# Edge stage of a graph kernel: vector messages summed whole in two fp32 matmuls of 512 columns, and a bias matmul over 128 zero-padded rows

## The chip, the cores and the metric

One Trainium2 chip, of which the kernel uses one core. The time is device microseconds of one execution of the whole program. A chip's engines are named as in the profile: PE is TensorE's matmul and PEld its weight load, DVE is VectorE, ACT is ScalarE, POOL is GpSimd, SP is SyncE, which here only issues DMAs.

## What is computed

A graph has 1250 nodes with 512 features and 21250 edges. Two layers follow one another, each with a residual and a layer norm. The first is a three-layer mean aggregation with dense weights. The second, the edge stage's, is this, cut to what is not thrown away:

```python
xs = x[:, :C] @ (W_in2f_s / np.sqrt(C))                       # per node, C = F = 128
xv = einsum('nci,cf->nfi', x[:, C:].reshape(n, C, 3), W_in2f_v) / np.sqrt(C)
sj, vj = xs[idx_j], xv[idx_j]                                 # gathered per edge
Yv = Y1_SCALE * r_ij / norm(r_ij)                             # direction, 3 numbers per edge
h = shifted_softplus(f_ij @ Wf1 + bf1)                        # 20 -> 128 features per edge
W = (h @ Wf2 + bf2) * rcut_ij[:, None]                        # filters, 4 x 128 of them are used
m_s  = stack([sj * Y0, einsum('efi,ei->ef', vj, Yv) / sqrt(3)]) * W[two of four]
m_va = sj[:, :, None] * Yv[:, None, :] * W[third]             # 3 x 128 per edge
m_vb = vj * Y0 * W[fourth]                                    # 3 x 128 per edge
agg = segment_sum([m_s, m_va, m_vb], idx_i, n)                # 8 x 128 sums per node
```

then two small dense layers per node, and the residual and the norm. All is float32.

## The kernel before

The program has three parts in time: edges are sorted into slots by the block of 128 nodes that they belong to; the mean aggregation runs as dense matmuls; and the edge stage runs over the sorted slots. The slots are T = 204 tiles of 128 edges, in G = 51 groups of GT = 4 tiles; all edges of a group belong to one block of nodes. `over_groups` unrolls the first two and the last three groups and loops over the rest in pairs (h is 0 or 1).

For each tile n = 4g + k the engines do this, each in the order of its own program, tied by semaphores:

- **POOL** gathers the tile's node rows for the next group by an indirect DMA (`gather`, L458). It also makes vb_lo = vb - vb_hi (L479, in float32r, 128x384), and once in a group two more subtractions, `split_features` (L485) and `split_hidden` (L493, 128x512), which gives the filter network's low part `hid[:, h, 1]`.
- **PE** in `weights` makes the four filters of a tile, 128 edges x 512, in one PSUM bank: the bias first (L1370, a bf16 matmul that contracts 3 rows of ones with the bias split into three bf16 parts), then three float32r matmuls of 512 columns (L1372: high x high, high x low, low x high). In `sums` it adds the tile's messages to the group's sums, 128 nodes x 1024 in two PSUM banks, by a one-hot matrix `hot` (edges x own node). A float32 matmul is written as one call and shows as two records of MATMUL and two of LDWEIGHTS.
- **DVE** in `messages` makes the messages (L1089, L1094, L1097, L1100, L1103 for `hot`, L1106). L1094 and L1100 have both tensor inputs in SBUF (`rows` and `dots`); L1089, L1097 and L1106 have one in PSUM. Once in a group come `finish_hidden` (L1067) and `add_sums` (L1116), which adds the two banks to `agg`.
- **ACT** starts the dot product (L726), makes vb_hi, vb rounded to float32r (L733), and the three parts of m_va (L735, in `direct`), and works on the next groups' filter network.

A tile's 8 sums of 128 columns are laid out as: columns 1 to 4 of `msg` (m_s's two and m_va's first two) in one bank; m_va's third in 128 columns of the second bank, and the three of m_vb in the other 384, as vb_hi and vb_lo:

```python
mm(ps[:, bank, :], own.bitcast(F32), msg[:, k, 1:5, :], ...)              # L1385, fp32, 512
mm(ps[:, bank + 1, 0:P], own.bitcast(F32), msg[:, k, 5, :], ...)          # L1387, fp32, 128
mm(ps[:, bank + 1, P:], own, vb_hi[:, k, :, :], ...)                      # L1389, fp32r, 384
pe.wait_ge(s["vb_lo"], n + 1)
mm(ps[:, bank + 1, P:], own, vb_lo[:, k, :, :], ...)                      # L1391, fp32r, 384
```

PE's order within tile n's step (`edge_group`) is: once in a group four transposes (L1356, before k = 2) or the filter network's first matmul (L1364, before k = 3); a wait until DVE has finished all of tile n; `weights` of tile n + 2; `sums` of tile n - 1. DVE's `messages` of tile n waits for `weights` of tile n, for the gathered rows, for the sums of tile n - 4 (four buffers of `msg`, `vb`, `hot`), for ACT's m_va parts of tile n - 4, for vb_lo of tile n - 4, and, ahead of L1094, for ACT's L726.

Ahead of the stage DVE prepares the weights; the bias is loaded by a DMA (L397) that repeats 512 numbers over 3 partitions, and split and picked with `sel3`, a 3 x 3 identity (L1043 to L1054). ACT waits for that DMA before it stages the first features.

Of the kernel before, what the change touches and what calls it, by code (L numbers as in the profile page):

```python
# [15 lines left out]
P = 128  # L16
# [12 lines left out]
M_SCALED, M_SA, M_SB, M_VA, M_ALL = 0, 1, 2, 3, 6  # L29
# [26 lines left out]
def gnn_resnorm(nc, x, src, dst, edge_f, edge_r, edge_w, ws_self, ws_neigh, bs,  # L56
# [21 lines left out]
    with ExitStack() as ctx:  # L78
# [6 lines left out]
        def at(offset, name, shape, dt=F32):  # L85
# [13 lines left out]
        bf_raw = tmp[0:3, 0, 0, :]  # L99
        bf_perm = tmp[0:3, 0, 1, :].rearrange("p (j f) -> p j f", j=4)  # L100
        bf_rest = tmp[0:3, 1, :, :]
        ones3 = sb("ones3", [3, P], BF16)
        sel3 = sb("sel3", [3, 3])
# [119 lines left out]
        bf3 = at(o + 7168, "bf3", [3, 4 * P], BF16)  # L223
        bf_part = at(o + 8192, "bf_part", [3, 2, 4 * P], BF16)
# [23 lines left out]
        vb = at(o, "vb", [P, 4, 3, P])  # L248
        vb_hi = at(o + 48 * P, "vb_hi", [P, 4, 3, P], F32R)
        vb_lo = at(o + 96 * P, "vb_lo", [P, 4, 3, P], F32R)  # L250
        o += 144 * P
        hot = at(o, "hot", [P, 4, P], F32R)
        o += 16 * P
        dots = x_in[:, :, 0:3 * P].rearrange("p u (i f) -> p u i f", i=3)
        msg = at(R_G + 4 * T * REC, "msg", [P, 4, M_ALL, P])
        assert 4 * T * REC + 16 * M_ALL * P <= 8 * NB * D
# [23 lines left out]
            "hid_abs", "hid_exp", "hid_ln", "hid_done", "w_ready", "msg_ready", "dot_step", "dot_begun", "act_turns", "hid_full", "hid_hi", "vb_hi", "vb_lo", "rec_hi",  # L280
# [58 lines left out]
        def _(sp):  # L339
# [57 lines left out]
            sp.dma_start(bf_raw, bf2[0:4 * P].rearrange("(a f) -> a f", a=1).to_broadcast([3, 4 * P])  # L397
# [13 lines left out]
        def _(pool):  # L411
# [51 lines left out]
            def edge_group(g, h):  # L463


                left = G - 1 - g if isinstance(g, int) else G
                if left >= 1:
                    copy_index(g + 1, 1 - h)
                for k in range(GT):
                    n = g * GT + k  # L470
                    if left >= 1:
                        gather(1 - h, k)
                    if k == 1 and left >= 2:

                        pool.wait_ge(s["rec_hi"], 2 * (g + 2) + 1)
                        split_features(g + 2)
                    pool.wait_ge(s["vb_hi"], n + 1)
                    atleast(pool, s["edges_summed"], n - 3)
                    pool.tensor_tensor(vb_lo[:, k, :, :], vb[:, k, :, :], vb_hi[:, k, :, :].bitcast(F32),  # L479
                                       ALU.subtract).then_inc(s["vb_lo"], 1)  # L480
                    if k == 1 and left >= 1:
                        split_hidden(g + 1, 1 - h)
# [29 lines left out]
        def _(act):  # L512
# [290 lines left out]
        def _(dve):  # L803
# [5 lines left out]
            v.memset(ones3[:, :], 1.0).then_inc(s["zeroed"], 1)  # L809
# [267 lines left out]
            def messages(g, h, k):  # L1077
# [5 lines left out]
                atleast(dve, s["vb_lo"], n - 3)  # L1083
# [13 lines left out]
                v.scalar_tensor_tensor(out=vb[:, k, :, :], in0=w[:, 3:4, :].to_broadcast([P, 3, P]), scalar=cutoff,  # L1097
# [71 lines left out]
        def _(pe):  # L1169
# [196 lines left out]
            def weights(g, h, k):  # L1366

                if k == 0:
                    pe.wait_ge(s["hid_done"], g + 1)
                mm(ps[:, 2 + k % 2, :], ones3[:, :], bf3[:, :], start=True, stop=False)  # L1370
                for j, (h_part, w_part) in enumerate(split):
                    last = mm(ps[:, 2 + k % 2, :], hid[:, h, h_part, k * P:(k + 1) * P], WF[:, w_part, :, :],  # L1372
                              start=False, stop=(j == 2))
                last.then_inc(s["w_ready"], 1)

            def sums(g, h, k):

                n = g * GT + k
                pe.wait_ge(s["va_ready"], 3 * n + 3)
                if k == 0:  # L1380
                    atleast(pe, s["agg_added"], g - 1)
                first, last_k = k == 0, k == GT - 1
                bank = 4 + 2 * h
                own = hot[:, k, :]
                mm(ps[:, bank, :], own.bitcast(F32), msg[:, k, 1:5, :], start=first, stop=last_k)  # L1385

                mm(ps[:, bank + 1, 0:P], own.bitcast(F32), msg[:, k, 5, :], start=first, stop=last_k,  # L1387
                   skip_group_check=True)
                mm(ps[:, bank + 1, P:], own, vb_hi[:, k, :, :], start=False, stop=False, skip_group_check=True)  # L1389
# [98 lines left out]
```

## Time and profile before

| | |
|---|---|
| median of the runs | 1331.84 us (3 runs, 1330.37 to 1336.43) |
| the profiled execution | 1332.73 us |
| its span, first to last instruction | 1331.0 us |
| mean granted TensorE clock | 0.974 of full speed |
| PE busy, share of the span | 1172.6 us, 88% |
| DVE busy | 1037.4 us, 78% |
| ACT busy | 803.3 us, 60% |
| POOL busy | 729.1 us, 55% |
| edge stage, first filter matmul to last add | 636.7 to 1279.3 us of the span |

Busy times are sums of the records' durations; on one engine neighbouring records overlap a little, so how long a piece of work holds an engine is best read from the start of one record to the start of the next. "Idle before" is the engine's idle time ahead of such instructions, with what ended it. The granted clock is given in tenths of full speed, which is 2.4 GHz.

### The profile page before, as it was taken

Reading aid. Unit: us, or ns where it says so; the run is one execution under the profiler, and the core shown is the slowest. Engines: PE = TensorE matmul, PEld = TensorE weight load, DVE = VectorE, ACT = ScalarE, POOL = GpSimd, SP = SyncE. Lnnn points to the kernel's source line nnn. Section 1 sums busy time; section 2 is a strip of 40 time slices with the busy share of each in tenths; the row PEclk is TensorE's granted clock in tenths of the full one; section 3 lists DMA queues with packets and bytes.
Section 4 is the critical chain, followed back from the end, with each engine's and each line's share of the span. In section 5 each row is a group of like instructions: output and inputs, shape, how many; then the busy total and the mean of one; then the engine's idle time right before and its main releaser. Section 6 shows DMA issues by size and latency. Waiting matters only on the chain.

```text
span 1331.0 us, 22533 instructions
## 1 busy us (share of the span) xinstructions
PE 1172.6 (88%) x5110; PEld 778.4 (58%) x5135; DVE 1037.4 (78%) x2397; ACT 803.3 (60%) x1885; POOL 729.1 (55%) x751
## 2 busy tenths in 40 slices
PE   1888788888999998996899999999989999999986
PEld 0555444445877887886555555555555555555564
DVE  9999887775342223345899999999999999999955
ACT  4455477776122113004688888888878888888754
POOL 2677788880000000002777877877877877877810
PEclk9999899999999999998799999999999999999998
DMA  7221111110001001105323222222222222222302
GB/s 251 60 63 12 13 11 11 10 11 5 31 10 63 1 1 41 33 15 206 94 80 87 85 80 87 86 79 87 87 77 84 82 88 82 84 87 85 84 6 78
DMA packets 38581, 84.36 MB, mean 63 GB/s; under 512 B 9024, under 2 KB 15496, under 8 KB 38275
## 3 DMA queue, kind: packets, MB, share of 16 engines
q0 software_dynamic: 21760, 56.41, 15.7%
q1 hardware_dynamic: 16768, 27.25, 6.1%
q8 instruction: 33, 0.54, 0.2%
q14 instruction: 20, 0.16, 0.0%
HBM read 72.19 MB, written 11.24 MB: 63 GB/s over the span
## 4 chain that ended last, share of the span: by engine, by line
PE 38%; DVE 32%; issue 12%; ACT 9%; DVEq 4%; ACTq 1%; POOL 1%; DMA 0%
PE ps L1298 11%; DVE x_in L1094 10%; PE ps L1191 8%; ACT msg L735 8%; PE ps L1262 8%; DVE vb L1097 5%; DVE spread L903 5%; DVE msg L1089 3%; DVE x_in L1100 2%; PE ps L1267 2%; PE ps L1210 2%; PE ps L1182 1%; DVE oh_dst L962 1%; DVE lo_hot L900 1%; DVEq L299 1%
## 5 line engine op out<-in xcount | busy, mean ns | idle before, releaser
L479 POOL TENSOR_TENSOR vb_lo<-vb,vb_hi 128x384 fp32r<-128x384 f32 x204 | 206.1, 1010 | 62.3 <-ACT vb_hi L733 61.2
L458 POOL DMA_INDIRECT rows<-node_rows,gather_idx x204 | 199.2, 976 | 68.1 <-POOL gather_idx L453 37.8
L1385 PE MATMUL ps<-msg,hot 128*128 128x512 f32 x408 | 210.0, 596 | 0.2 <-DVE msg L1106 0.2
L1372 PE MATMUL ps<-WF,hid 128*128 128x512 f32 x612 | 199.6, 435 | 0.0
L735 ACT ACTIVATE msg<-msg,rec 128x128 f32<-128x128 f32 x612 | 198.2, 386 | 0.0
L497 POOL MEMSET agg<- 128x5120 f32 x1 | 4.4, 4365 | 301.6 <-PE ps L1191 301.6
L733 ACT ACTIVATE vb_hi<-vb 128x384 fp32r<-128x384 f32 x204 | 106.4, 521 | 102.0 <-DVE vb L1097 99.2
L1298 PE MATMUL ps<-GN,AT_r 128*128 128x512 f32 x600 | 155.2, 409 | 3.4 <-DVE GN L886 3.4
L962 DVE TENSOR_SCALAR oh_dst<-iota_n,dst 128x1280 bf16<-128x1280 int16 x204 | 121.0, 614 | 33.0 <-PE ps L1267 32.7
L1094 DVE SCALAR_TENSOR_TENSOR x_in<-rows,rec,x_in 128x128 f32<-128x128 f32 x204 | 144.2, 707 | 0.0
L1262 PE MATMUL ps<-oh_dst,oh_own 128*128 128x512 bf16 (+1 forms) x588 | 119.6, 347 | 22.6 <-issue 11.2
L444 POOL DMA_INDIRECT edge_slots<-erec_b,row_i x96 | 122.0, 1270 | 29.3 <-issue 29.3
L1387 PEld LDWEIGHTS ps<-msg,hot 128*128 128x128 f32 x408 | 77.8, 191 | 99.0 <-issue 99.0
L1372 PEld LDWEIGHTS ps<-WF,hid 128*128 128x128 f32 x612 | 100.5, 191 | 56.3 <-issue 47.3
L1298 PEld LDWEIGHTS ps<-GN,AT_r 128*128 128x128 f32 x600 | 112.2, 190 | 27.4 <-issue 4.3
L1370 PE MATMUL ps<-bf,ones 3*128 3x512 bf16 x204 | 79.6, 390 | 52.9 <-DVE msg L1106 46.1
L1097 DVE SCALAR_TENSOR_TENSOR vb<-ps,rec,rows 128x384 f32<-128x384 f32 x204 | 123.4, 605 | 0.0
L1100 DVE SCALAR_TENSOR_TENSOR x_in<-rows,rec,x_in 128x128 f32<-128x128 f32 x204 | 116.4, 570 | 0.0
L1089 DVE SCALAR_TENSOR_TENSOR msg<-ps,rec,rows 128x256 f32<-128x256 f32 x204 | 97.3, 477 | 10.0 <-PE ps L1372 4.0
L444 POOL DMA_INDIRECT edge_slots<-tmp,row_i x64 | 77.3, 1208 | 49.4 <-DMA edge_slots<-pads 30.2
L903 DVE TENSOR_SCALAR spread<-iota_n,key 125x204 f16<-125x204 int16 x340 | 102.6, 392 | 0.0
L1262 PEld LDWEIGHTS ps<-oh_dst,oh_own 128*128 128x128 bf16 x612 | 56.0, 98 | 78.5 <-DVE oh_dst L962 28.0
(220 smaller groups left out, 2328.4 us busy)
## 6 DMA issues: line engine op xcount, KB each, us to landing
x_in<-in_x SPq DMA_DIRECT2D x18, 256.0 KB, 5.2
edge_slots<-pads SPq DMA_DIRECT2D x12, 272.0 KB, 6.9
rec<-edge_slots SPq DMA_DIRECT2D x1, 3264.0 KB
rows<-node_rows,gather_idx POOLq DMA_INDIRECT x204, 3.4
raw<-in_L_gnn_Ws_neigh SPq DMA_DIRECT2D x3, 1024.0 KB, 6.9
node_rows<-TAB SPq DMA_DIRECT2D x10, 256.0 KB, 2.6
out<-X SPq DMA_DIRECT2D x9, 256.0 KB
raw<-in_L_gnn_Ws_self SPq DMA_DIRECT2D x2, 1024.0 KB, 5.2
```

Of the source, the lines that this page charges most:

```text
L444: pool.indirect_dma_start(out=slots[:, :], out_offset=bass.IndirectOffsetOnAxis(ap=row_i[:, t:t + 1], axis=0), in_=pieces[i][:, t - a, :], ...
L458: pool.indirect_dma_start(out=rows[:, h, k, :], out_offset=None, in_=table[:, :], in_offset=bass.IndirectOffsetOnAxis(ap=gather_idx[:, h, ...
L479: pool.tensor_tensor(vb_lo[:, k, :, :], vb[:, k, :, :], vb_hi[:, k, :, :].bitcast(F32), ALU.subtract).then_inc(s["vb_lo"], 1)
L735: act.activation(msg[:, k, M_VA + i, :], msg[:, k, M_SCALED, :], ACT.Copy, scale=rec[:, bass.ds(n * REC + C_DIR + i, 1)]).then_inc(s["va_r ...
L903: v.tensor_scalar(spread[:, t % RING, u, :], iota_n[0:EP, 0:T], hi1[:, t:t + 1], value[:, t:t + 1], ALU.is_equal, ALU.mult).then_inc(s["sp ...
L1094: v.scalar_tensor_tensor(out=dots[:, k, 1, :], in0=r[:, 2, :], scalar=y(1), in1=dots[:, k, 0, :], op0=ALU.mult, op1=ALU.add).then_inc(s["d ...
L1097: v.scalar_tensor_tensor(out=vb[:, k, :, :], in0=w[:, 3:4, :].to_broadcast([P, 3, P]), scalar=cutoff, in1=r[:, 1:4, :], op0=ALU.mult, op1= ...
L1100: v.scalar_tensor_tensor(out=dots[:, k, 2, :], in0=r[:, 3, :], scalar=y(2), in1=dots[:, k, 1, :], op0=ALU.mult, op1=ALU.add).then_inc(s["d ...
L1262: mm(psf[:, 1536 * h + a:1536 * h + z], oh_own[:, h, k, :], oh_dst[:, h * GT + k, a:z], start=(k == 0), stop=False)
L1298: last = mm(ps[:, bank, :], AT_r[:, j, b * P:(b + 1) * P], GN[:, part, j, :], start=(part == 0 and j == 0), stop=(part == 1 and j == NB - 1))
L1372: last = mm(ps[:, 2 + k % 2, :], hid[:, h, h_part, k * P:(k + 1) * P], WF[:, w_part, :, :], start=False, stop=(j == 2))
L1385: mm(ps[:, bank, :], own.bitcast(F32), msg[:, k, 1:5, :], start=first, stop=last_k)
```

## The change

The vector messages m_vb go into `msg` in float32 like all others (three more slots, M_VB = 6 to 8), and the sums of a tile are two float32 matmuls of 512 columns. vb_hi and vb_lo, with ACT's and POOL's instructions that made them and the semaphores between, are gone. `hot` is float32. ACT's `direct` waits for DVE's first message instruction of the tile instead of the second. The bias operands have 128 rows, of which rows 3 to 127 of `bf3` are zero: `ones_bf` is 128 x 128, `sel3` is 128 x 3, and the DMA and DVE's preparation cover 128 partitions.

```diff
-        vb = at(o, "vb", [P, 4, 3, P])
-        vb_hi = at(o + 48 * P, "vb_hi", [P, 4, 3, P], F32R)
-        vb_lo = at(o + 96 * P, "vb_lo", [P, 4, 3, P], F32R)
-        hot = at(o, "hot", [P, 4, P], F32R)
+        msg = at(o, "msg", [P, 4, M_ALL, P])
+        hot = at(o, "hot", [P, 4, P])
...
-            sp.dma_start(bf_raw, bf2[0:4 * P].rearrange("(a f) -> a f", a=1).to_broadcast([3, 4 * P])
+            sp.dma_start(bf_raw, bf2[0:4 * P].rearrange("(a f) -> a f", a=1).to_broadcast([P, 4 * P])
...
-                    pool.wait_ge(s["vb_hi"], n + 1)
-                    atleast(pool, s["edges_summed"], n - 3)
-                    pool.tensor_tensor(vb_lo[:, k, :, :], vb[:, k, :, :], vb_hi[:, k, :, :].bitcast(F32),
-                                       ALU.subtract).then_inc(s["vb_lo"], 1)
...
-                act.wait_ge(s["msg_ready"], 4 * n + 2)
-                act.activation(vb_hi[:, k, :, :], vb[:, k, :, :], ACT.Copy).then_inc(s["vb_hi"], 1)
+                act.wait_ge(s["msg_ready"], 4 * n + 1)
+                act.sem_inc(s["act_turns"], 1)
...
-                atleast(dve, s["vb_lo"], n - 3)
...
-                v.scalar_tensor_tensor(out=vb[:, k, :, :], in0=w[:, 3:4, :].to_broadcast([P, 3, P]), scalar=cutoff,
+                v.scalar_tensor_tensor(out=msg[:, k, M_VB:M_VB + 3, :], in0=w[:, 3:4, :].to_broadcast([P, 3, P]), scalar=cutoff,
...
-                mm(ps[:, 2 + k % 2, :], ones3[:, :], bf3[:, :], start=True, stop=False)
+                mm(ps[:, 2 + k % 2, :], ones_bf[:, :], bf3[:, :], start=True, stop=False)
...
-                mm(ps[:, bank, :], own.bitcast(F32), msg[:, k, 1:5, :], start=first, stop=last_k)
-
-                mm(ps[:, bank + 1, 0:P], own.bitcast(F32), msg[:, k, 5, :], start=first, stop=last_k,
-                   skip_group_check=True)
-                mm(ps[:, bank + 1, P:], own, vb_hi[:, k, :, :], start=False, stop=False, skip_group_check=True)
-                pe.wait_ge(s["vb_lo"], n + 1)
-                mm(ps[:, bank + 1, P:], own, vb_lo[:, k, :, :], start=False, stop=last_k,
-                   skip_group_check=True).then_inc(s["edges_summed"], 1)
+                mm(ps[:, bank, :], own, msg[:, k, M_SA:M_SA + 4, :], start=first, stop=last_k)
+                mm(ps[:, bank + 1, :], own, msg[:, k, M_SA + 4:M_ALL, :], start=first, stop=last_k
+                   ).then_inc(s["edges_summed"], 1)
```

## Rows read from the trace of the kernel before

**Rows 1.** The page's first two parts: busy times, and the granted TensorE clock in tenths, 40 slices.

```profile
PE 1172.6 (88%) x5110; PEld 778.4 (58%) x5135; DVE 1037.4 (78%) x2397; ACT 803.3 (60%) x1885; POOL 729.1 (55%) x751
...
PEclk9999899999999999998799999999999999999998
```

**Rows 2.** The chain that ended last, in order of time: start, us, what.

```profile
742.64 1.10 DVE x_in L1094
...
966.85 1.10 DVE x_in L1094
```

**Rows 3.** Groups by line, 740 to 980 us: shapes, count, busy us, mean ns, idle before.

```profile
L479 POOL TENSOR_TENSOR vb_lo<-vb,vb_hi 128x384 fp32r<-128x384 f32 x78 | 78.7, 1009 | 20.2 <-ACT vb_hi L733 19.8
...
L1094 DVE SCALAR_TENSOR_TENSOR x_in<-rows,rec,x_in 128x128 f32<-128x128 f32 x78 | 54.2, 695 | 0.0
...
L1100 DVE SCALAR_TENSOR_TENSOR x_in<-rows,rec,x_in 128x128 f32<-128x128 f32 x77 | 44.0, 572 | 0.0
...
L1370 PE MATMUL ps<-bf,ones 3*128 3x512 bf16 x77 | 29.6, 385 | 20.3 <-DVE msg L1106 18.0
```

**Rows 4.** Timeline of DVE, one group: start, us, line, operation, out<-in, shapes.

```profile
1004.94 0.34 DVE L1094 SCALAR_TENSOR_TENSOR x_in<-rows,rec,x_in 128x128 f32<-128x128 f32 x1
...
1008.13 0.57 DVE L1100 SCALAR_TENSOR_TENSOR x_in<-rows,rec,x_in 128x128 f32<-128x128 f32 x1
...
1010.87 1.06 DVE L1100 SCALAR_TENSOR_TENSOR x_in<-rows,rec,x_in 128x128 f32<-128x128 f32 x1
...
1012.84 1.26 DVE L1094 SCALAR_TENSOR_TENSOR x_in<-rows,rec,x_in 128x128 f32<-128x128 f32 x1
```

**Rows 5.** Timeline of POOL in the same group.

```profile
1007.68 0.97 POOL L458 DMA_INDIRECT rows<-node_rows,gather_idx  x1
...
1010.50 1.27 POOL L493 TENSOR_TENSOR hid<-h_full,hid 128x512 fp32r<-128x512 f32 x1 [0.26 <-ACT hid L715]
...
1012.92 1.02 POOL L479 TENSOR_TENSOR vb_lo<-vb,vb_hi 128x384 fp32r<-128x384 f32 x1
```

**Rows 6.** Timeline of PE in the same group.

```profile
1006.58 0.39 PE L1370 MATMUL ps<-bf,ones 3*128 3x512 bf16 x1 [1.08 <-DVE msg L1106]
...
1007.70 1.02 PE L1385 MATMUL ps<-msg,hot 128*128 128x512 f32 x2
1008.56 0.38 PE L1387 MATMUL ps<-msg,hot 128*128 128x128 f32 x2
...
1009.23 0.39 PE L1370 MATMUL ps<-bf,ones 3*128 3x512 bf16 x1
...
1011.78 0.60 PE L1356 MATMUL ps<-ident,rec_f 128*128 128x128 f32 x4
1012.50 0.39 PE L1370 MATMUL ps<-bf,ones 3*128 3x512 bf16 x1
...
1015.40 0.39 PE L1370 MATMUL ps<-bf,ones 3*128 3x512 bf16 x1
```

**Rows 7.** Timeline of PE in two earlier stages, counts (300 us) and dense layers (371 us).

```profile
299.63 0.49 PE L1262 MATMUL ps<-oh_dst,oh_own 128*128 128x512 bf16 x2
299.87 0.82 PE L1267 MATMUL ps<-AT_r,ident_r 128*128 x3
300.54 2.34 PE L1262 MATMUL ps<-oh_dst,oh_own 128*128 128x512 bf16 x12
...
370.93 0.60 PE L1182 MATMUL ps<-ident,tmp 128*128 128x128 f32 x4
371.29 0.25 PE L1296 MATMUL ps<-ones_r,AT_r 128*128 128x2 f32 x1
```

**Rows 8.** Timeline of DVE before the stage, and the chain's row of its first bias.

```profile
616.93 0.23 DVE L1043 TENSOR_SCALAR wf_scaled<-wf_raw 128x128 f32<-128x128 f32 x1 [1.30 <-DMA tmp<-in_L_gnn_bf]
...
623.86 0.69 DVE L1061 TENSOR_TENSOR WF<-wf_scaled,WF 128x512 fp32r<-128x512 f32 x1
...
636.69 0.58 PE ps L1370
```

More of the change, by code:

```diff
@@ L25 @@
 NF = C_ONE + 1
-M_SCALED, M_SA, M_SB, M_VA, M_ALL = 0, 1, 2, 3, 6
+M_SCALED, M_SA, M_SB, M_VA, M_VB, M_ALL = 0, 1, 2, 3, 6, 9
 N_SUMS = 8
@@ L98, in gnn_resnorm @@
         tmp = sb("tmp", [P, 2, 2, D])
[L99 to L103, printed above, removed]
+        bf_raw = tmp[:, 0, 0, :]
+        bf_perm = tmp[:, 0, 1, :].rearrange("p (j f) -> p j f", j=4)
+        bf_rest = tmp[:, 1, :, :]
+        ones_bf = sb("ones_bf", [P, P], BF16)
+        sel3 = sb("sel3", [P, 3])
         ident = sb("ident", [P, P])
@@ L222, in gnn_resnorm @@
         W2 = at(o + 6144, "W2", [P, 2, P])
-        bf3 = at(o + 7168, "bf3", [3, 4 * P], BF16)
-        bf_part = at(o + 8192, "bf_part", [3, 2, 4 * P], BF16)
+        bf3 = at(o + 7168, "bf3", [P, 4 * P], BF16)
+        bf_part = at(o + 8192, "bf_part", [P, 2, 4 * P], BF16)
         rec = at(R_G, "rec", [P, T * REC])
@@ L246, in gnn_resnorm @@
         assert o <= R_HT + 4 * K * NP
-        vb = at(o, "vb", [P, 4, 3, P])
-        vb_hi = at(o + 48 * P, "vb_hi", [P, 4, 3, P], F32R)
-        vb_lo = at(o + 96 * P, "vb_lo", [P, 4, 3, P], F32R)
-        o += 144 * P
-        hot = at(o, "hot", [P, 4, P], F32R)
+        msg = at(o, "msg", [P, 4, M_ALL, P])
+        o += 16 * M_ALL * P
+        hot = at(o, "hot", [P, 4, P])
         o += 16 * P
         dots = x_in[:, :, 0:3 * P].rearrange("p u (i f) -> p u i f", i=3)
-        msg = at(R_G + 4 * T * REC, "msg", [P, 4, M_ALL, P])
-        assert 4 * T * REC + 16 * M_ALL * P <= 8 * NB * D
         assert o <= R_G
@@ L279, in gnn_resnorm @@
             "table_written", "prep", "staged_f", "f_turned", "ft_copied", "hid_ready", "turns", "pe_turns",
-            "hid_abs", "hid_exp", "hid_ln", "hid_done", "w_ready", "msg_ready", "dot_step", "dot_begun", "act_turns", "hid_full", "hid_hi", "vb_hi", "vb_lo", "rec_hi",
+            "hid_abs", "hid_exp", "hid_ln", "hid_done", "w_ready", "msg_ready", "dot_step", "dot_begun", "act_turns", "hid_full", "hid_hi", "rec_hi",
             "va_ready", "edges_summed", "agg_added", "agg_zeroed", "filter_prep", "idx_copied",
@@ L469, in edge_group @@
                 for k in range(GT):
-                    n = g * GT + k
                     if left >= 1:
@@ L808, in _ @@
             v.memset(half[:, :], 0.5).then_inc(s["zeroed"], 1)
-            v.memset(ones3[:, :], 1.0).then_inc(s["zeroed"], 1)
+            v.memset(ones_bf[:, :], 1.0).then_inc(s["zeroed"], 1)
             v.memset(bucket_end[:, 0:1], 0.0).then_inc(s["zeroed"], 1)
```

## Prediction

> **What bounds the kernel now.** I read the page first. TensorE is the busiest engine over the whole span, but that is an average over stages; its clock is granted nearly in full all along [rows 1]. The chain of waits gives the edge stage's beat: the same kind of DVE instruction stands on it at 742.64 and at 966.85 us, nine pairs of groups later [rows 2]. That is 24.91 us for a pair and 12.46 us for a group of four tiles; 51 groups make nearly all of the stage's 643 us. Since the stage repeats itself 51 times, what the change is worth is read from one group: which engine has no gap in it.
>
> The groups by line in an even stretch, 740 to 980 us (19.3 groups), show that TensorE does have gaps: it stood idle ahead of the bias matmul for 20.3 us, 1.05 us in a group, waiting for DVE's last message [rows 3]. So TensorE needs 12.46 - 1.05 = 11.4 us for a group, and DVE is what it waits for. The timeline of DVE says why DVE takes so long. An undisturbed L1094 or L1100 takes 0.34 us; others take 0.57, 1.06 and 1.26 [rows 4]. Beside each long one stands a POOL instruction: L1094 at 1012.84 beside vb_lo (L479) at 1012.92, L1100 at 1010.87 inside POOL's L493, L1100 at 1008.13 beside a gather's issue [rows 4, 5]. Both DVE lines have two inputs in SBUF, and the long ones end about when POOL's subtraction does. Over the stretch L1094 has a mean of 0.695 and L1100 of 0.572 [rows 3], so DVE loses (0.695 - 0.34 + 0.572 - 0.34) x 4 = 2.35 us in a group to this. Without it DVE needs 12.46 - 2.35 = 10.1 us.
>
> The Trainium skill (SBUF — State Buffer) gives this as a rule: VectorE and GpSimd share a port pair as an exclusive lock, and a VectorE instruction with two SBUF inputs blocks against a GpSimd one that reads SBUF. The trace agrees, with 0.34 against 1.26 us.
>
> **The change part by part, in microseconds for a group.**
>
> *POOL.* Four vb_lo of 1.01 go [rows 3]. POOL was not the bound; the gain is DVE's. What remains there against DVE: one L493, which made an L1100 take 1.06 instead of 0.34, 0.72 [rows 4, 5]; gathers, 0.57 - 0.34 = 0.23 at a hit, and I count one, as POOL has no vb_lo to pace it and issues gathers early; L485, of which I allow the same 0.23. DVE then needs 10.1 + 0.72 + 0.23 = 11.05, or 11.3 with L485. At the worst all four gathers hit (0.92), L485 twice that of one (0.46), L493 as before: 12.2. At best only L493 hits: 10.8. `hot` as float32 and L1097's new target change no shape; I cost them at nothing.
>
> *ACT.* Four roundings go, and `direct` starts earlier. ACT waited for DVE before and had slack, so this is worth nothing by itself; it only brings m_va earlier.
>
> *TensorE, bias and filters.* With 3 rows, bias and three filter matmuls, 4 x 512 = 2048 columns, take from 1006.58 to 1007.70, 1.12 [rows 6]. The count stage has a stretch with 128 rows throughout and the same change of type: bf16 of 512 and 256 columns, then L1267 with 512, 512 and 256, again 2048 columns, from 299.63 to 300.54, 0.91 [rows 7]. The 0.21 between them is a gap behind the 3-row matmul, and 128 rows take it away. I take 0.91. If row count means nothing here, it stays 1.12.
>
> *TensorE, sums.* Before, 1007.70 to 1009.23, 1.53; one fp32 pass of 512 columns takes (1008.56 - 1007.70) / 2 = 0.43 [rows 6]. After, four passes, 1.72. Of the 1.53, the two big passes are 0.86, the two of 128 columns a quarter of that, 0.21, and two float32r ones of 384 columns at 0.91 / 2048 a column are 0.34: 1.41. So about 0.11 was a gap ahead of the 3-row bias, which goes too.
>
> *TensorE, once a group.* Four transposes ahead of a 3-row bias hold it from 1011.78 to 1012.50, 0.72; four others ahead of full rows 0.36 to the start of the next kind of matmul [rows 6, 7], which itself begins some 0.1 late at that record: I take 0.45. L1364's 512 columns are 0.23.
>
> Sum for TensorE: 4 x (0.91 + 1.72) + 0.45 + 0.23 = 11.2. As a check, the same sum for before: 2.65 + 3.27 + 2.90 + 2.65, from the starts of L1370 at 1006.58, 1009.23, 1012.50 and 1015.40 [rows 6], is 11.47, close to the 11.4 above. So the extra passes (+0.19 a tile net) and the lost gaps (-0.21 a tile, and the transposes' 0.27) cancel: TensorE ends where it was, at 11.2 to 11.4, and what is won is its waiting.
>
> The Trainium skill (TensorEngine Tiling (Array Packing), Key Properties) has a rule for the gap: a change of tiling mode drains TensorE. Taken alone it gives what the rows give, full rows in place of a few save the drain. Another page of the Trainium skill (TensorE: Matmul & The Clock Gate, LDWEIGHTS) speaks against the padding: a weight load with few rows takes as long as one with 128, as columns alone count. By that alone the padding buys nothing, and TensorE stays with its gaps, the slower rival below.
>
> *Preparation.* The bias DMA writes 128 partitions instead of 3. DVE waited for it until 616.93 and ended its preparation at 624.55; the first bias matmul comes at 636.69 [rows 8]. 12 us of cover: nothing. DVE's preparation has the same elements per partition, so it costs the same.
>
> *What is coupled.* `weights` of tile n + 2 waits for DVE's tile n, and DVE's tile n + 2 for those filters. With TensorE at 2.63 a tile, DVE gets its filters about 1.2 after the step's start (0.91 and some 0.3 for the end and the semaphore), works 11.05 / 4 = 2.8, and is done at 4.0, while TensorE wants it at 5.26. A slack of 1.3 us takes up most bursts (`add_sums`, L1067, a blocked L1100), not all. Filters of the next group also need DVE, ACT and POOL in turn (L1067, rounding, L493 of 1.27 [rows 5]), some 2.9 us, beside TensorE's 2.63 + 0.45: covered by 0.2.
>
> **The forecast.** TensorE 11.2 and DVE 11.05 to 11.3 are nearly level, and two level engines wait for each other a little: 11.4 us for a group, where 0.1 to 0.2 is my allowance for that. The stage wins 12.46 - 11.4 = 1.06, times 51 groups 54 us. From the profiled execution, 1332.7 us (span 1331.0 and 1.7 around it), that is 1278.7; the median of the runs before is 0.9 lower: **1278 us**. Its own range: 11.2 to 11.6 a group, 1267 to 1288.
>
> **The rivals.**
>
> - *DVE stays the bound by POOL's other work* (11.6 to 12.2 a group; 11.9 gives 1332.7 - 0.56 x 51 = 1304 us). For it: POOL's L493 and gathers remain, and they now fall wherever POOL is free. Against: their prices in the rows are small, and vb_lo was the one that came four times. 1288 to 1320. Chance 0.15.
> - *The gap does not depend on rows, so TensorE becomes the bound, and slower than before.* Place: behind and ahead of each bias matmul. Price: 0.21 and 0.11 at each of four tiles and 0.27 at the transposes; 11.2 + 4 x 0.21 + 3 x 0.11 + 0.27 = 12.65, 0.19 over the present beat, 1332 + 0.19 x 51 = 1342 us. It decides from the point where gaps pass 12.46 - 11.2 = 1.26 us a group. The rule on LDWEIGHTS named above leads here. Against: the weight load waited only around the 3-row matmul, and the count stage has no such gap. Chance 0.05.
> - *The change does not help DVE*: the long L1094 have another cause than vb_lo, or the filter network's chain through three engines takes the place of the wait. Beat 12.3 to 12.5, 1324 to 1334 us. Against: lengths and ends match POOL's. Chance 0.05.
> - *Cheaper than the sum*: neither level engine waits, and DVE's stalls shrink so far that TensorE sets 11.1 or less, 1332 - 1.36 x 51 = 1263 us or a little more. Chance 0.05.
>
> The forecast holds 0.70. Range 1264 to 1304: it takes in the forecast, most of the cheap side and half of the first rival. A measurement of this kernel can tell about 0.5% from no change, here 6.7 us. Faster by more than that are the forecast, the first and the last rival: 0.91 with a sliver of the third; same 0.03; slower 0.06.
>
> **What would show it.** Right: L1094's mean falls from 0.695 to 0.34 to 0.45; L1100 keeps one long one in a group; L1370 to L1385 takes 0.91 to 0.95; sums take 1.72; DVE now has idle time ahead of L1089, ended by TensorE's L1372, and TensorE's idle ahead of L1370 falls below 0.3 a group. Wrong: the weight load of L1372 still waits 0.2 behind the bias; L1094 stays long beside gathers or L485; ahead of L1370 stands POOL's L493 as releaser. The prediction would fail most by TensorE's sum, since it is made of two pieces that cancel: 0.1 us more at each tile is 20 us.

## The result, and the profile after

The changed kernel takes 1264.95 us in the median of 4 runs (1262.11 to 1266.9); the kernel before took 1332.54 in the median of its 4 beside them. The ratio is 0.947, 95% interval 0.945 to 0.950: 5.3% faster. The two medians differ by 67.6 us, where 54 were forecast. The median itself lies just inside the range of 1264 to 1304; by the ratio, on the old median of 1331.84, it is 1262 us, just under its low end.

The page's busy times, the granted clock, and who ended the chain:

```profile
PE 1159.4 (92%) x4726; PEld 745.4 (59%) x4727; DVE 958.2 (76%) x2397; ACT 700.8 (55%) x1681; POOL 526.2 (42%) x547
...
PEclk9998989999999999999889999999999999999988
...
PE 84%; DVE 10%; issue 2%; ACT 1%; POOL 0%; DMA 0%; DVEq 0%; ACTq 0%
```

The kernel before, the shares of its chain:

```profile
PE 38%; DVE 32%; issue 12%; ACT 9%; DVEq 4%; ACTq 1%; POOL 1%; DMA 0%
```

Answering to [rows 1]: the clock is as before, and TensorE's share of the chain of waits has gone from 38% to 84%. Below, the groups by line of 740 to 980 us, the view of [rows 3]. L1079, L1084, L1087, L1090, L1093 and L1096 are the old L1089 to L1106; L1360 is the bias, L1362 the filters, L1375 and L1376 the sums; L454, L476 and L484 on POOL are the gather and the two subtractions that remain (L458, L485, L493 before).

```profile
L1093 DVE TENSOR_SCALAR hot<-iota_n,own 128x128 f32<-128x128 int16 x86 | 46.7, 543 | 0.0
L1079 DVE SCALAR_TENSOR_TENSOR msg<-ps,rec,rows 128x256 f32<-128x256 f32 x86 | 41.1, 478 | 7.9 <-PE ps L1362 6.8
...
L1360 PE MATMUL ps<-bf,ones_bf 128*128 128x512 bf16 x86 | 32.9, 382 | 0.0
...
L1084 DVE SCALAR_TENSOR_TENSOR x_in<-rows,rec,x_in 128x128 f32<-128x128 f32 x86 | 29.2, 339 | 0.0
L1090 DVE SCALAR_TENSOR_TENSOR x_in<-rows,rec,x_in 128x128 f32<-128x128 f32 x86 | 29.1, 339 | 0.0
```

In the same 240 us there are 86 tiles instead of 77. TensorE's idle time ahead of the bias is 0.0 where it was 20.3 [rows 3]; DVE now has idle time ahead of its first message instruction, ended by TensorE's filters. Both lines that POOL used to block have a mean of 339 ns, where they had 695 and 572 [rows 3]. But L1093, the one-hot, has a mean of 543.

The timeline of TensorE over one group answers to [rows 6]:

```profile
1034.13 0.38 PE L1360 MATMUL ps<-bf,ones_bf 128*128 128x512 bf16 x1
1034.16 1.04 PE L1362 MATMUL ps<-WF,hid 128*128 128x512 f32 x3
1035.04 1.02 PE L1375 MATMUL ps<-msg,hot 128*128 128x512 f32 x2
1035.90 1.02 PE L1376 MATMUL ps<-msg,hot 128*128 128x512 f32 x2
1036.76 0.60 PE L1346 MATMUL ps<-ident,rec_f 128*128 128x128 f32 x4
1037.19 0.38 PE L1360 MATMUL ps<-bf,ones_bf 128*128 128x512 bf16 x1
...
1040.06 0.39 PE L1360 MATMUL ps<-bf,ones_bf 128*128 128x512 bf16 x1
...
1042.70 0.38 PE L1360 MATMUL ps<-bf,ones_bf 128*128 128x512 bf16 x1
...
1045.33 0.38 PE L1360 MATMUL ps<-bf,ones_bf 128*128 128x512 bf16 x1
```

Bias and filters take 1035.04 - 1034.13 = 0.91, the sums 1.72, the transposes 0.43, and a group 1045.33 - 1034.13 = 11.20 us without a hole in it. The first filter matmul's record begins 0.03 after the bias's, where before it began 0.31 after.

DVE and POOL at the group's slow place, which answers to [rows 4, 5]:

```profile
1034.12 0.34 DVE L1090 SCALAR_TENSOR_TENSOR x_in<-rows,rec,x_in 128x128 f32<-128x128 f32 x1
1034.38 1.32 DVE L1093 TENSOR_SCALAR hot<-iota_n,own 128x128 f32<-128x128 int16 x1
1035.61 0.33 DVE L1096 SCALAR_TENSOR_TENSOR msg<-x_in,rec,ps 128x128 f32<-128x128 f32 x1
```

```profile
1034.27 1.34 POOL L484 TENSOR_TENSOR hid<-h_full,hid 128x512 fp32r<-128x512 f32 x1 [1.43 <-ACT hid L706]
```

The one-hot is made in 0.28 us elsewhere. Here it takes 1.32 and ends 0.1 after POOL's L484: one blocked instruction of some 1.05 us a group is left, and it is now L1093, which has one tensor input.

By beat I mean from here on a group's time in the loop, half the median distance between DVE's adds two groups apart. It is 12.46 us before and 11.19 after.

### The profile page after: what moved, and what is told of

Its sections match the earlier page's. It is cut to its first block, busy times and chain, and to the rows that moved or that the text cites. A ratio compares the mean times of both kernels' runs of the same rounds, so it can differ in the third digit from the quotient of the medians.

```text
span 1264.0 us, 20923 instructions
## 1 busy us (share of the span) xinstructions
PE 1159.4 (92%) x4726; PEld 745.4 (59%) x4727; DVE 958.2 (76%) x2397; ACT 700.8 (55%) x1681; POOL 526.2 (42%) x547
## 3 DMA queue, kind: packets, MB, share of 16 engines
HBM read 72.45 MB, written 11.24 MB: 66 GB/s over the span
## 4 chain that ended last, share of the span: by engine, by line
PE 84%; DVE 10%; issue 2%; ACT 1%; POOL 0%; DMA 0%; DVEq 0%; ACTq 0%
PE ps L1375 14%; PE ps L1376 14%; PE ps L1288 12%; PE ps L1362 11%; PE ps L1252 9%; PE ps L1181 9%; DVE spread L894 5%; PE ps L1360 4%; PE ps L1257 2%; PE ps L1200 2%; PE ps L1346 2%; PE ps L1172 1%; PE ps L1354 1%; PE ps L1417 1%; DVE lo_hot L891 1%
## 5 line engine op out<-in xcount | busy, mean ns | idle before, releaser
L454 POOL DMA_INDIRECT rows<-node_rows,gather_idx x204 | 198.7, 974 | 83.1 <-POOL gather_idx L449 38.6
L1362 PE MATMUL ps<-WF,hid 128*128 128x512 f32 x612 | 215.3, 460 | 0.0
L1376 PE MATMUL ps<-msg,hot 128*128 128x512 f32 x408 | 208.3, 592 | 0.0
L1375 PE MATMUL ps<-msg,hot 128*128 128x512 f32 x408 | 208.1, 591 | 0.0
L726 ACT ACTIVATE msg<-msg,rec 128x128 f32<-128x128 f32 x612 | 198.2, 387 | 8.3 <-DVE msg L1079 8.2
L1362 PEld LDWEIGHTS ps<-WF,hid 128*128 128x128 f32 x612 | 117.7, 192 | 48.5 <-issue 33.8
L1376 PEld LDWEIGHTS ps<-msg,hot 128*128 128x128 f32 x408 | 77.2, 189 | 97.8 <-issue 97.8
L1288 PEld LDWEIGHTS ps<-GN,AT_r 128*128 128x128 f32 x600 | 111.2, 188 | 27.1 <-issue 4.3
L1087 DVE SCALAR_TENSOR_TENSOR msg<-ps,rec,rows 128x384 f32<-128x384 f32 x204 | 124.0, 608 | 0.0
L1079 DVE SCALAR_TENSOR_TENSOR msg<-ps,rec,rows 128x256 f32<-128x256 f32 x204 | 97.5, 478 | 21.2 <-PE ps L1362 18.6
L1093 DVE TENSOR_SCALAR hot<-iota_n,own 128x128 f32<-128x128 int16 x204 | 104.7, 513 | 0.0
L484 POOL TENSOR_TENSOR hid<-h_full,hid 128x512 fp32r<-128x512 f32 x51 | 66.9, 1312 | 77.1 <-ACT hid L706 77.1
L977 DVE SCALAR_TENSOR_TENSOR tmp<-ps,inv_deg,bias 128x512 f32<-128x512 f32 x30 | 22.5, 751 | 91.0 <-PE ps L1181 90.7
L605 ACT ACTIVATE AT_r<-ps 128x1280 f32 x51 | 63.1, 1238 | 46.0 <-PE ps L1257 46.0
```

The source lines that it names most:

```text
L454: pool.indirect_dma_start(out=rows[:, h, k, :], out_offset=None, in_=table[:, :], in_offset=bass.IndirectOffsetOnAxis(ap=gather_idx[:, h, ...
L1087: v.scalar_tensor_tensor(out=msg[:, k, M_VB:M_VB + 3, :], in0=w[:, 3:4, :].to_broadcast([P, 3, P]), scalar=cutoff, in1=r[:, 1:4, :], op0=A ...
L1288: last = mm(ps[:, bank, :], AT_r[:, j, b * P:(b + 1) * P], GN[:, part, j, :], start=(part == 0 and j == 0), stop=(part == 1 and j == NB - 1))
L1375: mm(ps[:, bank, :], own, msg[:, k, M_SA:M_SA + 4, :], start=first, stop=last_k)
L1376: mm(ps[:, bank + 1, :], own, msg[:, k, M_SA + 4:M_ALL, :], start=first, stop=last_k).then_inc(s["edges_summed"], 1)
```

## The experiments

Theory A, as I held it when I read the result: TensorE alone sets the changed kernel's beat, and DVE is free just because of what POOL no longer does. Theory C is the prediction's: two level engines that wait for each other. Each kernel was timed against the kernel before (1331.8 to 1334.6 us in the median, in the four sets). "Changed" in a diff is the changed kernel.

### The two halves of the change by themselves

The messages whole, but the bias over 3 rows:

```diff
-                mm(ps[:, 2 + k % 2, :], ones_bf[:, :], bf3[:, :], start=True, stop=False)
+                mm(ps[:, 2 + k % 2, :], ones_bf[0:3, :], bf3[0:3, :], start=True, stop=False)
```

> The changed kernel with the bias matmul contracting 3 rows again (the same operands, rows 0 to 2); the vector messages stay whole. Theory A (the gap around the 3-row matmul is real and TensorE alone sets the changed kernel's beat, 11.16 us a group): 0.21 behind and 0.11 ahead of each bias and 0.27 at the transposes come back, 4 x 0.21 + 3 x 0.11 + 0.27 = 1.44 us a group, 73 us in all: about 1338 us, slower than the kernel before. Theory B (rows do not matter, the gain is all from POOL's and ACT's work taken away): 1265 us, as the changed kernel. If only the gap behind the bias is real: 0.84 a group, 1308 us.

Measured 1326.31 us, ratio 0.995 (0.994 to 0.997), beat 12.37. The timeline of its TensorE:

```profile
1034.15 0.39 PE L1360 MATMUL ps<-bf,ones_bf 3*128 3x512 bf16 x1
1034.47 0.96 PE L1362 MATMUL ps<-WF,hid 128*128 128x512 f32 x3
1035.27 1.02 PE L1375 MATMUL ps<-msg,hot 128*128 128x512 f32 x2
1036.12 1.02 PE L1376 MATMUL ps<-msg,hot 128*128 128x512 f32 x2
1037.08 0.38 PE L1360 MATMUL ps<-bf,ones_bf 3*128 3x512 bf16 x1
```

Bias and filters are back at 1.12, and from L1376 to the next bias it is 0.96 instead of 0.86. So the gaps are real, 0.20 behind and 0.10 ahead of every bias: 11.19 + 4 x 0.30 = 12.39, beside the 12.37 measured. TensorE alone bounds this kernel: it has no idle time in 740 to 980 us, and DVE has 32.1 us ahead of its first message instruction. The 0.27 that I had put on the transposes was too much: there too it is 0.10.

The other half, the kernel before with 128 rows:

```diff
-                mm(ps[:, 2 + k % 2, :], ones3[:, :], bf3[:, :], start=True, stop=False)
+                mm(ps[:, 2 + k % 2, :], ones_bf[:, :], bf3[:, :], start=True, stop=False)
```

(with the preparation of the change.)

> The kernel before with the 128-row bias alone; the messages still split. Theory A: DVE stays the bound at 12.46 us a group, TensorE only waits longer ahead of the bias: within 0.5% of 1332 us, and the idle time ahead of L1370 grows from 1.05 to about 2.4 us a group. Rival (the loop through TensorE's filters to DVE also costs something before): 0.2 to 0.6 us a group faster, 1302 to 1322 us.

Measured 1332.5 us, ratio 1.000 (0.999 to 1.001), beat 12.45. DVE was the bound, and TensorE only got more to wait, as its row of the groups by line, 740 to 980 us, shows:

```profile
L1370 PE MATMUL ps<-bf,ones_bf 128*128 128x512 bf16 x58 | 22.6, 390 | 28.7 <-DVE msg L1106 27.4
```

I had expected TensorE's waiting to grow to 2.4 us a group. These 28.7 us are 1.5, and with the 5.4 that the same view has ahead of the filters (L1372) 1.8. The column counts from the modelled end of the record before, which is late. From start to start, against the same steps where nothing is waited for, it is 2.4.

So one half gives 0.5%, the other nothing, and both together 5.3%: each took away the cost of one engine while the other stood at nearly the same beat.

### Is TensorE the only bound of the changed kernel?

The bias matmul twice:

```diff
+                mm(ps[:, 2 + k % 2, :], ones_bf[:, :], bf3[:, :], start=True, stop=True)
                 mm(ps[:, 2 + k % 2, :], ones_bf[:, :], bf3[:, :], start=True, stop=False)
```

> The changed kernel with the bias matmul issued twice (the second overwrites the first). Theory A (TensorE alone sets the beat): 512 columns at 0.215 us four times a group, 0.86 us, 44 us in all: 1309 us, and no idle TensorE. Theory C (the two engines are level, and some of the beat is DVE's, as the prediction had it): less than 35 us, under 1300 us.

Measured 1310.07 us, beat 12.06 = 11.19 + 4 x 0.216: the whole added work shows, 45 us. Theory C would have hidden some of it.

One more instruction a tile on DVE:

```diff
+                v.scalar_tensor_tensor(out=idle_out[:, k, :], in0=w[:, 3, :], scalar=cutoff,
+                                       in1=r[:, 1, :], op0=ALU.mult, op1=ALU.mult)
```

> The changed kernel with one more DVE instruction per tile: a message instruction of 128 columns with one input in PSUM, into a place that nobody reads; some 0.26 us from start to start, 1.04 us a group. How far is DVE below TensorE in the changed kernel? In its profile DVE is idle ahead of L1079 for 7.9 us in 240 (21.5 groups), 0.37 us a group. Theory A (TensorE alone bounds, DVE has just that much to spare): DVE becomes the bound and the beat grows by 0.67 us, 1299 us. Theory C (level engines wait for each other, nothing to spare): by the whole 1.04 us, 1318 us. Theory D (DVE is far below): 1265 us.

Measured 1278.09 us, ratio 0.958 (0.955 to 0.962), beat 11.39: neither 1265 nor 1299. DVE got 1.04 us a group more and the beat grew by 0.2. The 0.37 us of idle time was not all that DVE had to spare, because the price of the block is elastic. In this kernel POOL's subtraction meets another instruction later in its run, L1093 (here the old L1090), with a mean of 456 instead of 339 ns. Four times the difference is 0.47, so the block costs some 0.45 us a group instead of 1.05. That and the 0.37 leave 0.1 of growth to expect; why it is 0.2 is not shown. The groups by line of this kernel, 760 to 980 us:

```profile
L1080 DVE SCALAR_TENSOR_TENSOR msg<-ps,rec,rows 128x256 f32<-128x256 f32 x78 | 37.3, 479 | 1.0
L1093 DVE SCALAR_TENSOR_TENSOR x_in<-rows,rec,x_in 128x128 f32<-128x128 f32 x77 | 35.1, 456 | 0.0
```

DVE has 1.0 us of idle time left ahead of its first message instruction in these 220 us, so DVE now sets the beat, 11.39, and TensorE, which needs 11.19, waits for it ahead of the bias.

POOL's L484 cut from 512 to 32 columns:

```diff
+                c = GSZ if isinstance(g, int) and g < 2 else 32
-                pool.tensor_tensor(hid[:, h, 1, :], h_full, hid[:, h, 0, :].bitcast(F32), ALU.subtract
+                pool.tensor_tensor(hid[:, h, 1, 0:c], h_full[:, 0:c], hid[:, h, 0, 0:c].bitcast(F32), ALU.subtract
```

> The changed kernel with POOL's other subtraction, L484 of the filter network's low part, cut from 512 to 32 columns after the first two groups (the low part of the other columns is then that of an earlier group). In the changed kernel the DVE instruction for hot stands behind L484 for 1.05 us in every group. Theory A (TensorE alone bounds; DVE's stall is covered by the filters made ahead): within 0.5% of 1265 us although DVE gets 1 us a group back. Theory C (level engines wait for each other): 0.1 to 0.3 us a group faster, 1250 to 1259 us.

Measured 1264.47 us, ratio 0.949 (0.945 to 0.952) beside the changed kernel's 0.947 (0.945 to 0.950), beat 11.19. DVE's rows of the groups by line, 740 to 980 us, show that it did get its microsecond back, and turned it into waiting (L1094 is the one-hot here):

```profile
L1080 DVE SCALAR_TENSOR_TENSOR msg<-ps,rec,rows 128x256 f32<-128x256 f32 x86 | 41.6, 483 | 26.4 <-ACT msg L727 12.2 <-PE ps L1363 12.0
...
L1094 DVE TENSOR_SCALAR hot<-iota_n,own 128x128 f32<-128x128 int16 x86 | 24.3, 283 | 0.0
```

Idle 26.4 us instead of 7.9, the one-hot 283 ns instead of 543, and not a tile more in 240 us. Theory C is out for this order of the queues: at some 11.1 us of DVE (measured below) beside 11.19, TensorE did not wait.

### Where does the cover come from?

TensorE's order within a step turned round:

```diff
+                    if k >= 1:
+                        sums(g, h, k - 1)
+                    elif not (isinstance(g, int) and g == 0):
+                        sums(g - 1, 1 - h, GT - 1)
                     if k + 2 < GT:
                         weights(g, h, k + 2)
                     elif left >= 1:
                         weights(g + 1, 1 - h, k + 2 - GT)
-                    if k >= 1:
...
```

> The changed kernel with TensorE's order within a step turned round: after its wait for DVE's tile n it adds the messages of tile n - 1 first (1.72 us) and then makes the filters of tile n + 2. The work of each engine is the same, the slack between them is not: the filters come 2.9 us after the step's start instead of 1.2, DVE needs some 2.8, and TensorE asks for the result 5.26 us after the start. Theory A (there is no mutual waiting in the changed kernel because of this slack of 1.3 us): with the slack gone the two wait for each other, 11.6 to 12.6 us a group, 1286 to 1336 us. Theory E (engines this level do not wait for each other in any case): 1265 us.

Measured 1290.35 us, ratio 0.968 (0.965 to 0.970), beat 11.72. The same instructions cost 0.53 us a group more once the filters are made last. TensorE and DVE of this kernel:

```profile
1034.89 1.05 PE L1362 MATMUL ps<-WF,hid 128*128 128x512 f32 x3
...
1037.50 0.38 PE L1360 MATMUL ps<-bf,ones_bf 128*128 128x512 bf16 x1
...
1038.74 1.10 PE L1375 MATMUL ps<-msg,hot 128*128 128x512 f32 x2 [0.16 <-issue]
```

```profile
1036.28 0.48 DVE L1079 SCALAR_TENSOR_TENSOR msg<-ps,rec,rows 128x256 f32<-128x256 f32 x1 [0.77 <-ACT msg L726]
...
1038.16 0.33 DVE L1096 SCALAR_TENSOR_TENSOR msg<-x_in,rec,ps 128x128 f32<-128x128 f32 x1
```

DVE begins the tile 0.34 after the end of its filters (1035.94). The view names ACT's L726, but by the program this instruction needs ACT's parts of four tiles earlier only, so I read it as the wait for the filters. TensorE begins the next sums 0.25 after DVE's L1096 ends (1038.49), 1.24 after the bias instead of 0.91. Each waits for the other: this is the mutual waiting that I had forecast, and the slack in the changed kernel's order is what kept it away.

### Was it POOL's subtraction that held DVE?

Left on POOL in the changed kernel, with the message waits as before:

```diff
+                    pool.wait_ge(s["msg_ready"], 4 * n + 2)
+                    pool.tensor_tensor(idle_out[:, k, :, :], msg[:, k, M_VB:M_ALL, :], msg[:, k, M_VB:M_ALL, :],
+                                       ALU.subtract).then_inc(s["vb_lo"], 1)
```

> The changed kernel with one subtraction of 128x384 per tile left on POOL (it subtracts the vector messages from themselves into a place that nobody reads); DVE waits for it four tiles later as before, TensorE does not. Theory A with the shared port (POOL's two-input reads block DVE's two-input instructions): L1084 and L1090 take up to 1.26 us again, DVE needs 10.8 + 1.4 to 2.3 = 12.2 to 13.1 us a group and is the bound: 1318 to 1335 us. Rival (the DVE stalls were not from that subtraction): 1265 us with L1084 and L1090 at 0.34 us.

Measured 1365.76 us, ratio 1.025, beat 13.16: the right bound, just over the 13.1 us a group that I had allowed. That I wrote 1335 us for it was a slip of the sum: 13.1 on the changed kernel's 11.19 is 97 us more, 1362. Three lines are blocked now, the one-hot (L1099 here) most of all, as the groups by line of DVE show, 740 to 980 us:

```profile
L1099 DVE TENSOR_SCALAR hot<-iota_n,own 128x128 f32<-128x128 int16 x73 | 59.4, 813 | 0.0
...
L1090 DVE SCALAR_TENSOR_TENSOR x_in<-rows,rec,x_in 128x128 f32<-128x128 f32 x72 | 40.4, 561 | 0.0
L1096 DVE SCALAR_TENSOR_TENSOR x_in<-rows,rec,x_in 128x128 f32<-128x128 f32 x73 | 37.5, 513 | 0.0
```

The other way round, the kernel before with the subtraction cut to 3 x 8 columns after the first group:

```diff
-                    pool.tensor_tensor(vb_lo[:, k, :, :], vb[:, k, :, :], vb_hi[:, k, :, :].bitcast(F32),
+                    c = P if isinstance(g, int) and g == 0 else 8
+                    pool.tensor_tensor(vb_lo[:, k, :, 0:c], vb[:, k, :, 0:c], vb_hi[:, k, :, 0:c].bitcast(F32),
```

> The kernel before with POOL's subtraction vb_lo cut, after the first group, from 3 x 128 columns to 3 x 8 (the low parts of the other columns stay those of the first group, so the sums are a little off); matmuls, waits and the 3-row bias as before. Theory A: the long L1094 and L1100 go but for L493's, DVE needs 11.1 us a group, and TensorE's 11.4 us of the kernel before become the bound: 12.46 - 11.4 = 1.06 us a group less, 1278 us. Rival (the DVE stalls come from POOL's other work or from having a POOL instruction at all): over 1310 us.

Measured 1270.81 us, ratio 0.954 (0.951 to 0.956), beat 11.24. Making one POOL instruction a quarter as long gains nearly as much as the whole change. It also corrects a reading of mine: TensorE's need in the kernel before is 11.24 us a group, not 11.4. ACT's roundings are still in this kernel, so the gain is not from their going. With the 128-row bias besides:

> The same cut of vb_lo and the 128-row bias, the messages still split on TensorE. TensorE then needs 4 x (0.915 + 1.42) + 0.67 = 10.0 us a group, less than in the changed kernel, so DVE's own need shows. Theory A: DVE needs 10.8 us: beat 10.8 to 11.0, 1248 to 1258 us. Theory C: DVE needs 11.1 to 11.3 us and waits besides, 1265 us or more.

Measured 1257.87 us, ratio 0.945 (0.942 to 0.947), beat 11.11, TensorE idle again (groups by line, 740 to 980 us):

```profile
L1371 PE MATMUL ps<-bf,ones_bf 128*128 128x512 bf16 x87 | 33.9, 389 | 15.2 <-DVE msg L1107 14.3 <-POOL hid L494 0.8
```

and of its DVE, 760 to 980 us:

```profile
L1101 DVE SCALAR_TENSOR_TENSOR x_in<-rows,rec,x_in 128x128 f32<-128x128 f32 x80 | 42.5, 531 | 0.0
...
L1104 DVE TENSOR_SCALAR hot<-iota_n,own 128x128 fp32r<-128x128 int16 x80 | 26.9, 336 | 0.0
```

TensorE needs only 10.0 us here by the sum above, so 11.11 is DVE's own need with what POOL still blocks: L1101 (the old L1100) is 0.19 over its 0.34, 0.76 us a group, and the one-hot 0.06 over its 0.28, 0.22 a group. The time is in theory A's range, at its end, but the need is theory C's: the prediction's 11.05 for DVE was right, my 10.8 too low.

### A version that beats both

TensorE is the bound, and ACT waits a lot, so ACT can put the bias into the PSUM bank and the filters' first matmul adds to it. First for all tiles:

```diff
+            def fill(g, h, k):
+                n = g * GT + k
+                act.wait_ge(s["msg_ready"], 4 * n + 4)
+                act.activation(ps[:, 2 + k % 2, :], bias[:, :], ACT.Copy).then_inc(s["bias_in"], 1)
...
-                mm(ps[:, 2 + k % 2, :], ones_bf[:, :], bf3[:, :], start=True, stop=False)
...
+                    pe.wait_ge(s["bias_in"], g * GT + k - 1)
```

> The changed kernel with the bias put into the PSUM bank by ACT (128x512 in float32, after DVE has finished the bank's last tile) in place of the bias matmul; the three filter matmuls add to it. TensorE's need falls by 4 x 0.23 = 0.93 us to 10.25 us a group, ACT's grows from 8.2 by 4 x 0.5 to 10.2 us, DVE's stays. Theory A: DVE's 10.8 us bounds, 1246 to 1255 us. Rival: ACT's copy stands between DVE's last message and the filters, its 0.6 us and its queue are not covered, and the beat is 11.2 us or more: 1265 us or slower.

Measured 1448.99 us, ratio 1.088, beat 14.83: the rival, whose 1265 or slower did not think of this much. TensorE and DVE take turns waiting for the copy and for each other, as the table of waits of 760 to 980 us shows (who waits for whom: us in all, number of waits, the longest in us):

```profile
PEld ps L1377 <- ACT ps L733: 72.0, 43, 2.8
...
DVE msg L1091 <- PE ps L1377: 57.5, 48, 2.1
PE ps L1377 <- ACT ps L733: 50.8, 30, 2.0
ACT f_t L689 <- PE ps L1358: 45.8, 15, 4.2
```

(The granted clock of 740 to 980 us is 0.96 in this kernel and 1.00 in the changed one, so a small part of the time may be the clock's.) The wait stands ahead of the filters, and behind it in TensorE's queue are the sums and the transposes for which ACT itself waits. With the sums moved ahead of the wait:

```diff
             def sums(g, h, k):
+                pe.wait_ge(s["msg_ready"], 4 * n + 4)
...
-                    pe.wait_ge(s["msg_ready"], 4 * (g * GT + k) + 4)
+                    if k >= 1:
+                        sums(g, h, k - 1)
...
                     if k + 2 < GT:
                         weights(g, h, k + 2)
...
-                    if k >= 1:
-                        sums(g, h, k - 1)
```

> The bias written by ACT as in the run before, but TensorE adds the messages of tile n - 1 before it waits for ACT's bias of tile n + 2, and no longer waits for DVE's tile n ahead of that; so ACT's copy runs beside the sums. TensorE's need 10.25 us a group, ACT's 10.2, DVE's 10.1 plus 0.45 to 1.05 for the stall beside L484. Theory (the 1449 us came from ACT's copy standing alone in the loop between DVE's last message and the filters): beat 10.7 to 11.3, 1240 to 1270 us. Rival (ACT's own queue, with its wait for TensorE's transposes, is the loop): over 1330 us.

Measured 1276.52 us, ratio 0.957 (0.954 to 0.960), beat 11.41. Order alone, of the sums and of the wait for DVE, was worth 172 us. Still it is over the 1270 that I had expected at most and does not pay, as TensorE goes on waiting for ACT for 14.7 us in 240. Then only one tile in four, with the changed kernel's order:

```diff
+            def fill(g, h):
+                act.wait_ge(s["msg_ready"], 16 * g + 16)
+                act.activation(ps[:, 3, :], bias[:, :], ACT.Copy).then_inc(s["bias_in"], 1)
...
+                if k != 1 or (isinstance(g, int) and g == 0):
+                    mm(ps[:, 2 + k % 2, :], ones_bf[:, :], bf3[:, :], start=True, stop=False, skip_group_check=True)
+                else:
+                    pe.wait_ge(s["bias_in"], g)
```

> The changed kernel with one of a group's four bias matmuls, that of the second tile, taken over by ACT, which writes the bias into the PSUM bank after DVE has finished the bank's last tile; TensorE's order as in the changed kernel. TensorE's need falls from 11.19 by 0.23 to 10.96 us a group. Theory A (TensorE alone bounds, and one copy of 0.6 us fits into its slack of 1.3 us): beat 10.96 to 11.1, 1253 to 1261 us. Rival (TensorE waits for the copy, or DVE at 11.1 us becomes the bound): 1262 us or slower.

Measured 1254.3 us, ratio 0.942 (0.940 to 0.943), below the changed kernel's interval: 5.9% faster than before. The beat is 10.97, as TensorE's sum says, and TensorE has no idle time in the groups by line of 740 to 980 us:

```profile
L1386 PE MATMUL ps<-msg,hot 128*128 128x512 f32 x176 | 89.8, 592 | 0.0
...
L1372 PE MATMUL ps<-WF,hid 128*128 128x512 f32 x262 | 87.5, 442 | 0.0
L1368 PE MATMUL ps<-bf,ones_bf 128*128 128x512 bf16 x55 | 20.8, 379 | 0.0
```

DVE's need must then be under 10.97 too, though it was 11.1 in the kernel with the thin subtraction and 128 rows. Its rows of the same groups by line, and one group's timelines, show why:

```profile
L1086 DVE SCALAR_TENSOR_TENSOR msg<-ps,rec,rows 128x256 f32<-128x256 f32 x88 | 42.5, 483 | 20.9 <-ACT msg L726 13.7 <-PE ps L1372 6.0
...
L1100 DVE TENSOR_SCALAR hot<-iota_n,own 128x128 f32<-128x128 int16 x88 | 24.8, 282 | 0.0
```

```profile
941.86 0.28 DVE L1100 TENSOR_SCALAR hot<-iota_n,own 128x128 f32<-128x128 int16 x1
942.06 0.34 DVE L1103 SCALAR_TENSOR_TENSOR msg<-x_in,rec,ps 128x128 f32<-128x128 f32 x1
942.95 0.48 DVE L1086 SCALAR_TENSOR_TENSOR msg<-ps,rec,rows 128x256 f32<-128x256 f32 x1 [0.55 <-ACT msg L726]
```

```profile
941.98 1.30 POOL L484 TENSOR_TENSOR hid<-h_full,hid 128x512 fp32r<-128x512 f32 x1 [1.43 <-ACT hid L706]
```

L484 now runs beside the end of the one-hot, L1103 and L1086, of which the last two have an input in PSUM, and beside DVE's waiting. None of the three is longer than elsewhere, and the one-hot has a mean of 282 instead of 543 ns: in this stretch the block costs nothing, and DVE has 20.9 us of idle time where it had 7.9.

## Why the prediction was right or wrong

- **DVE was the bound and POOL's subtraction held it: right.** L1084 and L1090 fell to 339 ns, the subtraction put back brought 13.16 us, and cut short in the kernel before it gave 11.24.
- **The 3-row bias has gaps: right.** 0.20 behind (forecast 0.21) and 0.10 ahead (0.11). That the two gaps pay just for the extra fp32 passes was right as well: TensorE needs 11.24 before and 11.19 after, where 11.2 was forecast for after.
- **DVE at 11.05: right as a sum, in part by luck, as the parts were wrong in the changed kernel.** I had L493 on the old L1100 and a gather at 0.23. After, the starts from L1084 and from L1090 to the next instruction lie between 0.259 and 0.262 us in all tiles of 740 to 980, gathers or not, so gathers block nothing. The 0.57 of L1100 in [rows 4] I had put beside the gather of [rows 5]; every one of its kind was followed at once by the other subtraction, L485, and so is a one-hot of some 0.57 in nearly every second group of the kernel with the thin subtraction and 128 rows. Whether L485 causes it was not tried. All of what is left falls on L1093, an instruction with one tensor input, which I had not counted as one that can be blocked.
- **Two level engines wait for each other, 0.1 to 0.2 us a group, so 11.4: this step failed.** It was the one number in the forecast with no row behind it. The beat is 11.19 and the allowance is nil: 0.21 x 51 = 10.7 us of the 13 that were missing. The prediction had worked out the slack of 1.3 us and then not believed it. Cutting L484 changed nothing; the slack taken away by TensorE's order cost 0.53 us a group.
- **The rival "cheaper than the sum", chance 0.05, came nearest.** Its first half holds, TensorE does not wait for DVE, and its 1263 us are 2 from the median. Its second half does not: DVE kept a block of 1.05 us, and TensorE set 11.19, not 11.1 or less.
- **The beat times 51: a little too small.** 12.46 - 11.19 = 1.27, times 51, is 65 us; the profiled executions differ by 67. The kernel before has a place in the middle where two groups together took 26.6 and, one group on, 27.1 us instead of 24.9, and the changed one has none.
- **The slower rival** (TensorE bound with the gaps, 12.65 us, 1342 us) was built as one half of the change, and came out at 12.37 and 1326 us. Its error is the 0.27 for the transposes. In [rows 6] the bias after the transposes starts late by 0.1 of gap and, as the rest is absent with 3 rows in the changed kernel, by a wait of 0.19 that the view does not name. "TensorE needs 11.4" was too high for the same reason.
- **The rules of the Trainium skill.** That a mode change drains TensorE (the Trainium skill, TensorEngine Tiling (Array Packing), Key Properties) agrees with the gaps of 0.20 and 0.10 us, if a matmul of 3 rows is another mode, which no run shows by itself. That rows do not matter for a weight load (the Trainium skill, TensorE: Matmul & The Clock Gate, LDWEIGHTS) agrees for the load itself, 90 ns with 3 rows and 98 with 128; the gaps stand around it. The lock (the Trainium skill, SBUF — State Buffer, Who interferes with whom) agrees with 1.26 against 0.34 us. The same section also has what I had left out: `tensor_scalar` can run in a mode with both ports and then contends as well. L1093 beside L484 agrees with it, 1.32 against 0.28 us; in which mode it ran no run shows.
- **Nothing for the preparation: right.** DVE's last instruction of it starts at 624.84, 1.0 later than [rows 8], and the first bias is at 636.14.

## What to carry to other kernels

Work out each engine's need for one turn of the loop, and price a change by the larger need after it, with nothing added for engines that are level as long as the order of the queues leaves a slack for the bursts, here 1.3 us for a block of 1.05. Where two engines are level, test the halves of a change together: alone they gave 0.5% and nothing, together 5.3%. A POOL subtraction beside DVE is paid by DVE, and what it costs depends on which instruction it meets: 1.05, 0.45 or no microseconds a group for the same L484.

## What the runs showed of the hardware that was not expected

- A DVE instruction with a single tensor input in SBUF (int16 in, 128 columns out) is blocked by a POOL subtraction just as one with two is: 1.32 us instead of 0.28, in float32 output. With float32r output it is up to 1.03 in the kernel before and, beside an L494 of 1.40, 1.39 in the kernel with the thin subtraction and 128 rows.
- Issuing a gather on POOL (0.97 us) blocks no DVE instruction of the changed kernel's loop: L1084 and L1090 keep 0.34 us and the one-hot 0.28 beside it.
- The same POOL subtraction does not lengthen DVE instructions that have an input in PSUM: L1103 keeps 0.34 and L1086 0.48 us beside the L484 of the last kernel.
- ACT can put a bias of 128x512 into a PSUM bank in 0.58 us, and float32r matmuls without a start add to it. In these kernels TensorE had written the whole bank with bias matmuls of its own before.
